# First routing seam: pad writes on two queues, bias products in parts, splits 8 to 15 inside the loop, row ring of six pairs

## The edit

Half of the sixteen pad writes go to ScalarE's queue (before, SyncE had twelve). The signals that rank 2 and rank 3 have landed stand two sends earlier, and the last one also waits for the later pads. The bias products of routing are divided: their banks are spread over all eight, five groups are added ahead of the loop and the other three behind its start. The splits of experts 8 and 9 move into the loop beside 10 to 15, and the loads and stores of 8 to 15 are shared by SyncE, ScalarE and GpSimd. The ring of row tiles grows from four to six pairs in both layers, with fetches four steps ahead instead of three; the buffer of routing's transposed rows lies in its last part. The clip moves from VectorE to GpSimd from pair 6 on instead of 14, and the count of real tiles moves into the loop. Semaphores for a staged expert are counted per expert.

```diff
@@ -286,6 +286,8 @@
             engine.wait_ge(self.s_pad[0], 16 * FIRST)
+        if stage == TOP - 2:
+            engine.wait_ge(self.s_pad[1], 16 * (NE - FIRST))
         engine.sem_inc(self.s_landed, 1)
...
@@ -397,29 +400,23 @@

-    def turn(self, e):
-
-        return (e, 1) if e < self.DIRECT else (self.DIRECT + (e - self.DIRECT) % self.STAGED, (e - self.DIRECT) // self.STAGED + 1)
-
     def parts(self, e):
     def load(self, queue, e):
-        n, nth = self.turn(e)
-        if nth > 1:
-            queue.wait_ge(self.s_out[n - self.DIRECT], 16 * (nth - 1))
+        if e - self.STAGED >= self.DIRECT:
+            queue.wait_ge(self.s_out[e - self.STAGED - self.DIRECT], 16)
         if e >= self.DIRECT:
-            queue.dma_start(self.staged(e)[:, 1, :].bitcast(fp32), self.w_raw[e]).then_inc(self.s_in[n], 16)
+            queue.dma_start(self.staged(e)[:, 1, :].bitcast(fp32), self.w_raw[e]).then_inc(self.s_in[e], 16)
         else:
-            queue.dma_start(self.ring1[:, e, 1, :].bitcast(fp32), self.w_raw[e, :, 0:HID]).then_inc(self.s_in[n], 16)
-            queue.dma_start(self.ring2[:, e, 1, :].bitcast(fp32), self.w_raw[e, :, HID:WCOLS]).then_inc(self.s_in[n], 16)
+            queue.dma_start(self.ring1[:, e, 1, :].bitcast(fp32), self.w_raw[e, :, 0:HID]).then_inc(self.s_in[e], 16)
+            queue.dma_start(self.ring2[:, e, 1, :].bitcast(fp32), self.w_raw[e, :, HID:WCOLS]).then_inc(self.s_in[e], 16)

     def high(self, act, e, some=range(3)):
-        n, nth = self.turn(e)
         for k in some:
             if k == 0:
-                act.wait_ge(self.s_in[n], 16 * nth if e >= self.DIRECT else 32)
+                act.wait_ge(self.s_in[e], 16 if e >= self.DIRECT else 32)
             scale = self.nw[:, k:k + 1] if k < KC else 1.0
...
@@ -462,7 +457,7 @@
     gT = c["gT"]
-    tT = m.sb("tT", [P, MOST_T, KC, P], fp32)
+    tT = routed.late_rows
     logit, left = (m.sb(n, [P, MOST_T, WIDE], fp32) for n in ("logit", "left"))
@@ -479,15 +474,16 @@
     psR = banks[5][:, 0:(MOST_T + 1) * NE].rearrange("p (t e) -> p t e", t=MOST_T + 1)
-    psN, psG, psB = banks[5], banks[6][0:NE, 0:MOST_T * P], [banks[n][:, 0:GPT * D] for n in (7, 1, 0)]
+    psN, psG, psB = banks[5], banks[6][0:NE, 0:MOST_T * P], [banks[n][:, 0:GPT * D] for n in (7, 1, 0, 3, 2, 4, 7, 5)]
     (s_var, s_root, s_norm, s_row, s_res, s_tp, s_tT, s_log, s_logit, s_diff, s_ex, s_sent, s_rank, s_gates, s_slot, s_gp, s_gT, s_b, s_x,
          "cols", "line"))
-    s_v, s_one = m.sem("v"), m.sem("one")
+    s_v, s_one, s_count = m.sem("v"), m.sem("one"), m.sem("count")
+    BEFORE_LOOP = 5
     s_tab, s_pad, s_ends = routed.s_tab, routed.s_pad, routed.s_ends
     places = c["places"].rearrange("p g t -> p (g t)")
-    IN_CYCLE, AFTER, EARLY_BIASES = ((4,), (5, 0), (6, 1), (7, 2), (3,)), (8, 9), 2
+    IN_CYCLE, EARLY_BIASES = ((4,), (5, 0), (6, 1), (7, 2), ()), 2

@@ -508,12 +504,10 @@
         first_biases(sp)
-        for e in (7, 8):
+        for e in (7, 8, 9):
             split.load(sp, e)
         sp.wait_ge(s_ends, 1)
-        pad_rows(sp, m.phase, table, rows, c, s_pad, FIRST, some=range(NE - FIRST))
-        for e in (9, 10):
-            split.load(sp, e)
+        pad_rows(sp, m.phase, table, rows, c, s_pad, FIRST, some=range(NE // 2))

@@ -598,7 +592,7 @@
                 dve.wait_ge(s_res, next(g for g in range(LAST + 1) if h in halves(g)) + 1)
-                dve.tensor_tensor(xv, xv, psB[h % len(psB)], ALU.add).then_inc(s_x, 1)
+                dve.tensor_tensor(xv, xv, psB[h], ALU.add).then_inc(s_x, 1)

@@ -633,15 +627,21 @@
         dve.tensor_copy(junk[:, :], c["zero"][:, 0:1]).then_inc(s_tab, 1)
-        split.low(dve, AFTER[0])
-        added(range(0, len(psB)))
+        added(range(0, BEFORE_LOOP))
+        split.low(dve, 3)
+        added(range(BEFORE_LOOP, TT // GPT))
+
+    def real_counts(dve):
+        one = Chain(dve, s_count)
         for k in range(TOP):
         dve.tensor_scalar(table[:, REAL:REAL + TOP * RINGS], real_n[:, :], 16.0, None, ALU.mult).then_inc(routed.s_real, 1)
-        split.low(dve, AFTER[1])
-        added(range(len(psB), TT // GPT))
+
+    def biases_added(pe):
+        pe.wait_ge(s_x, TT // GPT)
+    routed.real_counts, routed.biases_added = real_counts, biases_added

@@ -671,7 +671,7 @@
                 send(n, k)
-                if n == 3:
+                if n == 1:
                     routed.landed(pool, k - 2)
@@ -738,21 +738,19 @@
                     split.high(act, e)
-            if 0 < g <= EARLY_BIASES:
+            if 0 < g <= EARLY_BIASES + 1:
                 residual(g - 1)
                 gates(g - 1)
+            if g == LAST - 1:
+                split.high(act, 3)
+        residual(LAST - 1)
+        residual(LAST)
+        gates(LAST - 1)
         act.wait_ge(s_ends, 1)
-        pad_rows(act, m.phase, table, rows, c, s_pad, FIRST, some=range(NE - FIRST, NE))
-        split.high(act, AFTER[0])
-        for g in range(EARLY_BIASES, LAST + 1):
-            residual(g)
-            gates(g)
-            if g == EARLY_BIASES:
-                split.high(act, AFTER[1])
-                stores(AFTER[0:1])
+        pad_rows(act, m.phase, table, rows, c, s_pad, FIRST, some=range(NE // 2, NE))
         act.wait_ge(s_bias, 16)
         act.activation(junk_s[:, :], c["zero"][:, 0:1], ACT.Sigmoid)
-        split.load(act, 11)
+        gates(LAST)

@@ -786,19 +784,25 @@

-        def biases(g):
+        def gate_turns(g):

             last.then_inc(s_gp, 1)
+
+        def biases(g):
+
             pe.wait_ge(s_gT, g + 1)
             for h in halves(g):
-                since(pe, s_x, h - len(psB) + 1)
+                if h == 6:
+                    pe.wait_ge(s_x, 1)
+                if h == 7:
+                    pe.wait_ge(s_tab, 1)
                 for j in range(GPT):
                     t = h * GPT + j - begin[g]
-                    last = pe.matmul(psB[h % len(psB)][:, j * D:(j + 1) * D], gT[:, t * P:(t + 1) * P], c["b2"][:, :], start=True, stop=True)
+                    last = pe.matmul(psB[h][:, j * D:(j + 1) * D], gT[:, t * P:(t + 1) * P], c["b2"][:, :], start=True, stop=True)
                 last.then_inc(s_b, 1)
@@ -809,12 +813,18 @@
             if 0 < g <= EARLY_BIASES:
+                gate_turns(g - 1)
                 biases(g - 1)
+            if g == EARLY_BIASES + 1:
+                gate_turns(g - 1)
+        biases(LAST - 2)
+        gate_turns(LAST - 1)
         pe.wait_ge(s_cols, 1)
         tile_turns(pe, c, tiles, psN).then_inc(s_line, 1)
-        for g in range(EARLY_BIASES, LAST + 1):
-            biases(g)
-        pe.wait_ge(s_x, TT // GPT)
+        biases(LAST - 1)
+        gate_turns(LAST)
+        biases(LAST)
+        pe.wait_ge(s_x, BEFORE_LOOP)

@@ -845,10 +855,11 @@

-    NBUF, NSEC, NY, RING, BANK, AHEADP, KEPT = 4, 5, RINGS, 4, 8, 3, 2 * RINGS
-    CLIP_FROM, BY_SP, BY_NEED = (14, EARLY, 0) if first_layer else (0, 0, 2)
+    NBUF, NSEC, NY, RING, BANK, AHEADP, KEPT = 4, 5, RINGS, 6, 8, 4, 2 * RINGS
+    CLIP_FROM, BY_SP, BY_NEED = (6, EARLY, 0) if first_layer else (0, 0, 2)
     FILL = 0 if first_layer else 7
     tb = m.sb("tb", [P, 2 * RING, ROWC], fp32)
+    routed.late_rows = tb[:, 8:12, :].rearrange("p n c -> p (n c)")[:, 0:8 * P].rearrange("p (t k n) -> p t k n", t=4, k=KC)
     w1, w2 = own.sb("w1", [P, NBUF, 2, HID], fp32r), own.sb("w2", [P, NSEC, 2, WCOLS - HID], fp32r)
@@ -925,13 +936,15 @@

-    HIGH_AT = {(0, 0): ((10, 0),), (0, 1): ((10, 1), (10, 2)), (1, 1): ((11, 0),), (2, 0): ((11, 1),), (2, 1): ((11, 2),),
-               (3, 0): ((12, 0),), (3, 1): ((12, 1),), (4, 0): ((12, 2),), (5, 0): ((13, 0),), (5, 1): ((13, 1),), (6, 0): ((13, 2),),
-               (7, 0): ((14, 0),), (7, 1): ((14, 1), (14, 2)), (9, 0): ((15, 0),), (9, 1): ((15, 1), (15, 2))}
-    LOW_AT = {(0, 1): ((10, 0),), (1, 0): ((10, 1),), (1, 1): ((10, 2),), (2, 0): ((11, 0),), (2, 1): ((11, 1),), (3, 0): ((11, 2),),
-              (3, 1): ((12, 0),), (4, 0): ((12, 1),), (4, 1): ((12, 2),), (5, 1): ((13, 0),), (6, 0): ((13, 1),), (6, 1): ((13, 2),),
-              (7, 1): ((14, 0),), (8, 0): ((14, 1),), (8, 1): ((14, 2),), (9, 1): ((15, 0),), (10, 0): ((15, 1),), (10, 1): ((15, 2),)}
-    STORE_AT, LOAD_AT, SECOND_LAG = {0: 9, 2: 10, 4: 11, 5: 12, 7: 13, 9: 14, 11: 15}, {1: 12, 3: 13, 5: 14, 6: 15}, 2
+    HIGH_AT = {(-1, 0): ((8, 0),), (-1, 1): ((8, 1), (8, 2)), (0, 0): ((9, 0),), (0, 1): ((9, 1), (9, 2)),
+               (1, 0): ((10, 0),), (1, 1): ((10, 1), (10, 2)), (2, 0): ((11, 0),), (2, 1): ((11, 1), (11, 2)),
+               (4, 0): ((12, 0),), (4, 1): ((12, 1), (12, 2)), (6, 0): ((13, 0),), (6, 1): ((13, 1), (13, 2)),
+               (7, 1): ((14, 0),), (8, 0): ((14, 1), (14, 2)), (9, 1): ((15, 0),), (10, 0): ((15, 1), (15, 2))}
+    LOW_AT = {(-1, 1): ((8, 0),), (0, 0): ((8, 1),), (0, 1): ((8, 2), (9, 0)), (1, 0): ((9, 1),), (1, 1): ((9, 2), (10, 0)),
+              (2, 0): ((10, 1),), (2, 1): ((10, 2), (11, 0)), (3, 0): ((11, 1),), (3, 1): ((11, 2),),
```

(43 more changed lines are left out.)

## What the kernel has to compute

```python
def ffn(x, norm_w, gate_w, gate_b, w1, b1, w2, b2):      # x: 2048 tokens x 256, 16 experts
    t = x * rsqrt(mean(x * x) + EPS) * norm_w
    logits = t @ gate_w.T + gate_b
    vals, idx = top_k(logits, 4)
    G = zeros(M, 16).set(idx, softmax(vals))
    h = einsum('mh,eoh->emo', t, w1) + b1
    a, b = minimum(h[..., ::2], 7.0), clip(h[..., 1::2], -7.0, 7.0)
    y = einsum('emi,edi->emd', a * sigmoid(1.702 * a) * (b + 1.0), w2) + b2
    return x + einsum('me,emd->md', G, y)

x = x + 0.5 * ffn(layernorm(x), ...)
x = x + attention(layernorm(x), w_q, w_k, w_v, w_o)      # 8 x 256 tokens, 16 heads of 16
x = x + 0.5 * ffn(layernorm(x), ...)
```

## The kernel as it stood

| what | before |
|---|---|
| median of three runs | 833.89 us (827.61 to 839.63) |
| the profiled execution, its time and its span | 834.18 us, 832.1 us |
| TensorE matmul, weight load | 706.8 us (85%), 560.6 us (67%) |
| VectorE, ScalarE, GpSimd | 587.3 us (71%), 441.2 us (53%), 391.3 us (47%) |
| mean busy share of the DMA engines from 80 to 110 us | 0.96 to 1.02 |
| memory traffic over the span | 188.87 MB, mean 227 GB/s |

### One profiled run, no edit

How to read it: one execution, slowest core, us unless ns; L and a number is a source line. 1 busy time by engine, 2 the same in 40 slices (tenths; PEclk the granted TensorE clock), 3 DMA queues, 4 the chain that set the end, 5 groups by cost and what they waited for, 6 DMA issues and landing times.

```text
span 832.1 us, 17715 instructions
## 1 busy us (share of the span) xinstructions
PE 706.8 (85%) x4754; PEld 560.6 (67%) x4754; DVE 587.3 (71%) x1332; ACT 441.2 (53%) x1066; POOL 391.3 (47%) x433
## 2 busy tenths in 40 slices
PE   2573676689998999878999999998799999999995
PEld 2451445567886888766777777666478878788773
DVE  3867376477775777736788988868777767667777
ACT  3562344255554555524777677664345555555551
POOL 5767742033443444642234534446524544444452
PEclk9999999699999999999999999999889999999998
DMA  7779999578877775345444333327756878786677
GB/s 301 265 299 352 377 328 333 207 274 278 259 245 244 254 241 159 121 154 201 153 153 173 145 144 117 109 87 263 240 155 238 262 238 270 251 265 205 205 276 237
DMA packets 87419, 188.87 MB, mean 227 GB/s; under 512 B 13072, under 2 KB 37920, under 8 KB 85792
## 3 DMA queue, kind: packets, MB, share of 16 engines
q1 hardware_dynamic: 47968, 101.32, 36.1%
q10 hardware_dynamic: 25584, 46.67, 16.8%
q0 software_dynamic: 13776, 39.75, 12.6%
HBM read 105.46 MB, written 65.45 MB: 205 GB/s over the span
## 4 chain that ended last, share of the span: by engine, by line
PE 35%; DVE 7%; issue 5%; POOL 4%; DMA 3%; ACT 1%; ACTq 1%; DVEq 0%; POOLq 0%
PE s_psT L1051 10%; PE s_psG L1075 4%; PE s_psO L1630 3%; PE s_psS L1595 3%; PE s_psG L1567 2%; DMA s_e_tb<-rows 2%; DVE s_a_nm L1863 2%; POOL kbuf L1261 2%; PE s_psS L1018 2%; POOL rows L1488 2%; PE s_psS L1032 2%; PE s_psT L1611 1%; PE s_psG L1580 1%; PE s_psT L1615 1%; PE s_psG L1677 1%
## 5 line engine op out<-in xcount | busy, mean ns | idle before, releaser
L1261 POOL DMA_INDIRECT kbuf<-f_e_ys,f_e_place x79 | 79.9, 1011 | 137.9 <-ACT f_e_ys L1206 127.8
L1051 PE MATMUL f_bank<-f_e_w,f_e_th 128*128 x316 | 121.5, 481 | 4.9 <-ACT f_e_th L1231 2.4
L1261 POOL DMA_INDIRECT kbuf<-s_e_own_ys,s_e_own_place x79 | 79.0, 1000 | 97.4 <-ACT s_e_own_ys L1206 84.7
L1051 PE MATMUL s_psT<-s_e_own_w,s_e_own_th 128*128 x316 | 114.8, 462 | 1.8 <-ACT s_e_own_th L1231 1.8
L1114 DVE TENSOR_TENSOR f_e_hb<-f_bank,f_e_bias 128x512 f32<-128x512 f32 x79 | 54.2, 686 | 64.7 <-PE f_bank L1051 64.7
L1488 POOL DMA_INDIRECT rows<-s_a_row,s_a_slot_i x64 | 63.0, 984 | 76.0 <-DVE s_a_slot_i L1990 59.0
L1863 DVE TENSOR_REDUCE s_a_nm<-s_psS 128x4 f32<-128x1024 f32 x64 | 78.2, 1222 | 27.9 <-PE s_psS L1595 27.5
L1114 DVE TENSOR_TENSOR s_e_own_hb<-s_psT,s_e_own_bias 128x512 f32<-128x512 f32 x79 | 54.3, 687 | 53.4 <-PE s_psT L1051 53.4
L1051 PEld LDWEIGHTS f_bank<-f_e_w,f_e_th 128*128 128x128 f32 x316 | 63.1, 200 | 27.1 <-issue 9.7
L657 POOL DMA_INDIRECT rows<-f_r_row,f_r_slot_i x64 | 66.1, 1033 | 29.5 <-issue 18.2
L2129 ACT ACTIVATE s_a_pT<-s_psT 128x1024 f32<-128x1024 f32 x62 | 63.3, 1021 | 31.0 <-PE s_psT L1615 30.5
(11 more groups left out here) (381 smaller groups left out, 1801.9 us busy)
## 6 DMA issues: line engine op xcount, KB each, us to landing
w_split<-stage ACTq DMA_DIRECT2D x12, 1536.0 KB, 6.5
f_e_w<-w_split SPq DMA_DIRECT2D x24, 512.0 KB, 4.6
s_e_own_w<-w_split SPq DMA_DIRECT2D x24, 512.0 KB, 4.7
s_e_tb<-rows ACTq DMA_DIRECT2D x80, 144.0 KB, 3.6
f_e_tb<-rows ACTq DMA_DIRECT2D x66, 144.0 KB
s_a_qs<-s_a_qk SPq DMA_DIRECT2D x32, 256.0 KB, 2.6
s_a_ks<-s_a_qk SPq DMA_DIRECT2D x30, 256.0 KB, 2.9
f_e_w<-w_split SPq DMA_DIRECT2D x24, 256.0 KB, 3.2
```

The lines of the kernel that those rows point to most:

```text
L1051: last = pe.matmul(psH[j][:, :], left[:, p % 2, j, k * P:(k + 1) * P], w1[:, bass.ds(buf, 1), h, k * I2:(k + 1) * I2], start=n == 0, stop= ...
L1261: pool.indirect_dma_start(out=kbuf[:, :], out_offset=bass.IndirectOffsetOnAxis(ap=place[:, i % KEPT:i % KEPT + 1], axis=0), in_=ys[:, n, : ...
```

## Timing with the edit

Faster: a run takes 3.0% less time than it did.

| what | before | after |
|---|---|---|
| median (range) | 832.36 us (827.61 to 839.63) | 808.5 us (804.28 to 811.38) |
| ratio of the times, 95% interval | | 0.9702 [0.9616, 0.9788], faster |
| the profiled execution, its time and its span | 834.18 us, 832.1 us | 809.67 us, 807.9 us |

The rows that answer to those of the earlier trace rows are these, from the timeline of the kernel after: ScalarE, then TensorE's first transposes of pairs 0, 5, 7, 8 and 11. The columns are start us, duration us, engine, line, instruction, and the idle time before it with what ended it.

A forecast was written before the change was run, and what follows sets the result against it. The prediction held that around the change no engine sets the pace; the order in which each engine's queue is written does. It summed 834 less 25, plus 6, less 4 to some 811 us, 797 to 828 in 8 of 10.

The forecast's parts named there:

- The early start: Start of the first loop: first transposes at about 87 us instead of 96.37, a lead that would not last.
- its first late fetch: First loop, step 3: ScalarE must stand there until all rows have landed, about 120 us.
- the seam's gain of 25 us: First loop to pair 11: pair 7 at about 128 us, pair 11 at 154 instead of 178.95, gaining 25.
- the deeper ring at 4 us: Later steps of both layers: saves at most the 4.1 and 7.8 us of row waits, counted as 4.
- The 6 us given back: Two more splits inside the loop, real counts on VectorE and squeezed weight traffic cost perhaps 6 us.
- a seam net of 19 us: The gain of 25 us by pair 11, less the 6 us for splits, counts and weight traffic.

## Review

### Why the prediction came near the time, and where it missed

**The main cause.** The kernel is 24 us faster because row tiles are fetched earlier and deeper. With only the ring of six pairs and the fetches four steps ahead put into the kernel before, it took 806.66 us, against 806.79 for the whole change (both with the loaded counts clamped at zero, which leaves the time as it was) and 832.11 before. Two parts of it were measured. With only the places of ScalarE's fetches changed (the eighth and the ninth pair's one loop step earlier, a ring of four) the kernel before took 822.26 us, against 830.12 unchanged beside it. The larger ring with one more step of reach brings the rest, 15.6 us there and 17.9 in the kernel after. Early start, pads, signals, bias products and splits bring nothing that can be measured, on top of the ring (806.79 and 806.66) or without it (824.72 with a ring of four, 822.26 for the fetches' places alone).

**The early start.** The prediction had the first pair at about 87 us instead of 96.37, and it came at 86.27. It also said that this lead would not last, because ScalarE would stand at its first late fetch. The lead went, but ahead of that fetch: it was 10.1 us at pair 0, 7.9 at pair 4 (110.57 against 118.44) and -0.2 at pair 5 (126.28), while the fetch left at 132.23. In between TensorE waited 7.24 us for VectorE, which stood behind ScalarE's split of expert 11, and ScalarE stood 8.21 us for that expert's raw weights. The rows of VectorE and TensorE:

```profile
119.51 0.75 DVE L428 SCALAR_TENSOR_TENSOR stage<-stage,all_nw 128x512 fp32r<-128x512 f32 x1 [5.42 <-ACT stage L421]
```

```profile
121.01 0.45 PE L1052 MATMUL f_bank<-all_ident,f_e_ac 128*128 128x128 f32 x1 [7.24 <-DVE f_e_al L1144]
```

A start put back to 100.97 us by idle products cost nothing (805.51 us). The prediction also misread what ScalarE waited 10.05 us for in the kernel before: by the order of its calls it was the split of expert 9, not 8, with the last two groups behind it, not three. The change moves both splits, so the forecast does not hang on it.

**The step that failed: the seam's gain of 25 us.** The prediction let the rows land at about 120 us, pair 7 follow at 128 and pair 11 at 154. In the profile after ScalarE's first fetch left at 132.23, pair 7 came at 142.78 and pair 11 at 168.49, a gain of 10.5. From pair 7 to pair 11 it took 25.7 us, as predicted (26). What failed is the landing, 12 us late, and the way from the fetch to pair 7, 10.6 us instead of 8. The prediction counted some 4 us from GpSimd's last send, taken at 116.1, to the landing; GpSimd waited 7.59 us for it after that send. And the send itself left at 124.15: the signals moved forward stand in GpSimd's queue ahead of further sends and held it for 2.29 and 4.31 us. In another profile of the change, with clamped counts, these were 2.29 and 1.32 us, the last send left at 119.20, the first fetch at 127.33, and pair 11 came at 162.38, a gain of 16.6. Both gains are short of 25, and the early signals and the early start are not their source: with the fetches' places alone pair 11 came at 166.36, a gain of 12.6. The stretches of the kernel before, of the whole change and of the fetches' places alone (us, busy time and count of each engine, granted clock, DMA share, GB/s) show both sides of it:

```profile
100.00:130.00 30.00, 22.06 (x93) 15.52 (x91) 18.76 (x31) 13.71 (x41) 15.14 (x15) 0.94 0.97 330
130.00:160.00 30.00, 17.62 (x88) 14.49 (x89) 15.90 (x27) 10.38 (x26) 5.88 (x6) 0.81 0.73 267
```

```profile
100.00:130.00 30.00, 20.77 (x86) 14.86 (x85) 18.04 (x29) 8.98 (x26) 16.59 (x16) 0.75 0.95 345
130.00:160.00 30.00, 25.14 (x131) 19.72 (x130) 22.58 (x42) 17.21 (x50) 13.77 (x17) 0.89 0.95 363
```

```profile
130.00:160.00 30.00, 25.58 (x147) 20.61 (x145) 22.79 (x38) 16.60 (x45) 8.24 (x9) 0.94 0.93 353
```

To 130 us nothing was gained: the DMA engines were as full before (0.97) as after (0.95), and TensorE did no more work. From 130 us the kernel before left them at 0.73 and TensorE busy for 17.62 of 30 us; with the fetches one step earlier, and nothing else changed but the clamps, they were at 0.93 and TensorE was busy for 25.58. There the gain of the seam lies. That the full DMA engines set when the rows landed is read from these shares; no run changed the traffic.

**The step that was mis-sized the other way: the deeper ring at 4 us.** The prediction took the row waits, 4.1 us in the first loop after 200 us and 7.8 in the second, as an upper bound and counted 4, without a reason for so small a part. After pair 11 the lead grew from 10.5 to 24.2 us, 13.7; with the whole change but a ring of four it grew by 1.0 (8.8 to 9.9). The waits were no bound. In the second loop the 3.46 us at its second pair stay (3.22 after), yet from the third pair to the last the lead grew by 5.8 us, where the kernel before lists 4.4 of waits. In the first loop the kernel before waited 3.21 us ahead of pair 24, and its timeline goes on:

```profile
254.78 0.48 PE L1018 MATMUL f_bank<-all_ident,f_e_tb 128*128 128x128 f32 x1 [3.21 <-DMA f_e_tb<-rows]
254.91 0.78 PE L1051 MATMUL f_bank<-f_e_w,f_e_th 128*128 x1
...
258.33 0.48 PE L1051 MATMUL f_bank<-f_e_w,f_e_th 128*128 x1
```

After the pause the same product takes 0.78 us instead of 0.48, until about 257.7 us, and the granted clock of the stretch from 255 to 262 us is 0.82 (1.00 in the kernel after): part of it ran at the lower of the two levels. Between pairs 23 and 27 the lead grew by 5.6 us, where the waits listed were 3.9 (3.21 and 0.65).

**The 6 us given back.** The prediction took 6 us off for more splits in the loop, real counts and weight traffic. No run isolates these; the ring alone, without them, is as fast as the whole change (806.66 and 806.79), so as a whole the rest costs nothing and gives nothing. That the forecast of 811 us is near 808.5 is luck: a seam net of 19 us was put too high by 8.5 and the ring's 4 too low by 9.7, and the two errors cancelled.

**Three queues for the splits.** Spreading their loads and stores over SyncE, ScalarE and GpSimd is part of that rest, which brought nothing beside the ring (806.79 us with it, 806.66 without). The Trainium skill, page DMA: Bandwidth & Descriptors, section Issuing engines are not separate DMA queues, says that transfers started by different engines run on the same 16 DMA engines and that spreading them only saves time on the issuing sequencers. The two times agree with it, though no run spreads the queues alone.

### What to carry to other kernels

Before taking work off the path to a loop's start, follow the lead to the first point where the loop must stand for something else: here 10 us of lead were gone at the sixth pair. In a queue that runs in order the place of a fetch counts, and not only what it waits for; one step earlier was worth 10.7 us at pair 8. A small row wait of TensorE that recurs should be priced at more than its idle time (here 11.4 us for 8.3 listed, in the two stretches put side by side above), and a deeper ring tried alone before the work around it is rearranged.

### What the runs showed of the hardware

The landing time of a 144 KB row tile spreads widely: in the first loop of the kernel after 2.1 us at the fastest, 3.9 in the median and 10.4 at the slowest. The Trainium skill, page SBUF — State Buffer, section The DMA setup-cost knee, models a transfer as some 2 us plus its bytes at 436 GB/s, by which an estimate for this tile is 2.3 us. The fastest agree with that; the others are longer, and the measurement decides: the reach of a fetch has to cover the slow ones.
